# The place of the product with ones inside a group of causal attention

## Chip, cores, metric

One core of a Trainium2 chip runs the whole program. The metric is device time in microseconds of one execution; lower is better. TensorE (PE) multiplies, ScalarE (ACT) applies functions, VectorE (DVE) reduces and copies, GpSimd (POOL) and SyncE (SP) mostly start transfers.

## What is computed

Eight sequences of 1024 tokens with 512 features pass through causal attention with 16 heads of 32, a residual layer norm, and a feed-forward layer that sends each token to one of eight experts, with another residual layer norm. The part that matters here is the attention:

```python
attn = jnp.einsum('bhqd,bhkd->bhqk', Q, K) * scale
attn = jnp.where(causal, attn, -jnp.inf)
probs = jax.nn.softmax(attn, axis=-1)
y = jnp.einsum('bhqk,bhkd->bhqd', probs, V)
y = y.transpose(0, 2, 1, 3).reshape(Bx, Sx, Dm)
return y @ W_O.T
```

## The kernel before

The attention runs as a loop over the eight batches (numbered from 0). A batch is done in four *units* of four heads, u = 0 to 3 (line 1015). A unit makes the transposed scores, keys on the partitions and queries in columns, in twelve *groups* (`SCORE_GROUPS`, line 364): a half of 512 queries with a block of 128 keys. The first half has four key blocks, the second eight. On the diagonal only the columns from the block on are wanted, so tiles are 512, 384, 256 or 128 columns wide (scores compute at least 256).

Four things happen to a group. `score_tile` (line 928) makes one tile per head into one of two banks, `score[h % 2]`; on the diagonal a second matmul adds a mask. ScalarE takes the exponential of each tile into `probs` (line 628), in order of the heads. `weigh(u, j, False)` (line 943) multiplies the four probability tiles with the values and adds into bank `y_ps`. `weigh(u, j, True)` multiplies the same tiles with ones and adds into bank `den_ps`, which gives the sums for the softmax. Each `weigh` is four matmuls, one for each head, each with 32 output rows at its own place of the array (`tile_position`), and shows as eight records. `weigh` with ones ends by counting up `probs_used`: the probabilities of this group may be overwritten, and after the last group of a half VectorE may copy `y_ps` (line 706) and transpose `den_ps` (line 714).

A score tile waits until the exponential of the tile two before it, which had its bank, is done (line 934). The product with values waits for all four exponentials of its group (line 951), and at the first group of a half for the copy of `y_ps`; the product with ones waits at the first group of a half for the transposition of `den_ps`.

PE executes in the order in which the program issues. The order of a *slot* j of a unit is a list of entries with weights (lines 1024 to 1030): the score tiles of group j (weight 1 each), the two products of group j - 1 (weight 4 each), and, for units 0 and 1 and j below 8, one or two third parts of a projection for unit u + 2 (`project`, four matmuls each, weight 4). The loop behind it (lines 1031 to 1038) issues the entries, and after each one as many of the slot's maxima tiles (`max_tile(u + 1, i)`, line 907) as the passed share of the weights asks for:

```python
for do, share in work:
    do()
    passed += share
    upto = len(maxed) * passed // total
    for i in maxed[laid:upto]:
        max_tile(u + 1, i)
    laid = upto
```

The maxima tiles compute scores of the next unit a first time, with queries on the partitions, and VectorE reduces each to its row maxima (line 682), which later keep the exponentials in range. There are 38 in a unit. They are issued in slots 2 to 9 of unit 0 and in slots 0 to 8 of units 1 and 2; unit 3 has none, as no unit follows, and instead has the first output projections behind slots 8, 9 and 10 (line 1047). After slot 11 both products of the last group follow (lines 1050 and 1051). Then come the rest of the output projection, the layer norm, the routing, and the values and first projections of the next batch. After the eight batches a second part computes the experts.

Of the kernel before, what the change touches and what calls it, by code (L numbers as in the profile page):

```python
# [146 lines left out]
def attend(nc, region_end, xt, xt_raw, x_t, x_rows, router_w_t, router_b, w_qk_parts, w_vo, dispatched):  # L147

    with ExitStack() as ctx:
        def sb(name, shape, dt=F32):  # L150
            return ctx.enter_context(nc.sbuf_tensor(name, shape, dt))
# [19 lines left out]
        sums = sb("sums", [P, BANK])  # L171
# [166 lines left out]
        def column(kb, t):  # L338

            return max(kb * P - t * BANK, 0)  # L340
# [3 lines left out]
        def pieces(j):  # L344

            return range((3 * j + 1) // 2, (3 * (j + 1) + 1) // 2) if j < 8 else ()
# [9 lines left out]
        def maxima(u, j):  # L356

            begin, end = MAX_GROUPS[u > 0]
            if not begin <= j < end or u + 1 == UNITS:
                return []  # L360
            return list(range(MTILES * (j - begin) // (end - begin), MTILES * (j + 1 - begin) // (end - begin)))
# [489 lines left out]
        def _(pe):  # L851
# [12 lines left out]
            def project(b, u, i, cs):  # L864

                o, t = divmod(i, HALVES)
                bank, _ = place_of(b, ("p", u, i))
                if 0 in cs:
                    begin(b, ("p", u, i))
                    if t == 0:  # L870
                        turn = tile_turn(b, u)
                        pe.wait_ge(w_in[o].sem, w_in[o].early(16) if b is None else w_in[o].at(b, 16 * turn))
                for c in cs:
                    k, (ws, xs) = c // 3, MM3[c % 3]
                    mm = nc.tensor.matmul(proj[bank][:, :], w_qk[:, o, ws, k, :], xt[:, xs, k, t * BANK:(t + 1) * BANK],  # L875
                                          start=c == 0, stop=c == 3 * KT - 1)
                if ALL[-1] in cs:
                    mm.then_inc(proj_full[bank].sem, 1)
# [23 lines left out]
            def one_pass(b, last):  # L902
                def stacks_ready(turns):
                    for s in range(2):
                        stacked(pe, b, s, 2 * turns)

                def max_tile(u, i):

                    qb, heads, j, cols, diag = MAX_TILES[i]
                    n = MTILES * u + i  # L910
                    bank = max_bank(u, i)
                    free = max_free[n % 2]
                    pe.wait_ge(free.sem, free.at(b, n // 2 if u else max(n // 2 - 1, 0)))
                    if n == 2:
                        pe.wait_ge(exp_done.sem, exp_done.at(b, 0))
                    for place, h in enumerate(heads):

                        to = min(place * cols + max(cols, 256), BANK)
                        mm = nc.tensor.matmul(bank[:, place * cols:to], q_st[u % SETS][0:3 * DH, h, qb * P:(qb + 1) * P],  # L919
                                              k_st[u % SETS][0:3 * DH, h, j * BANK:j * BANK + to - place * cols],  # L920
                                              start=True, stop=True, skip_group_check=True)
                    if diag is not None:
                        for place in range(len(heads)):
                            mm = nc.tensor.matmul(bank[:, place * cols + diag:place * cols + diag + P], ident_b[:, :], mask_qk[:, :],  # L924
                                                  start=False, stop=True, skip_group_check=True)
                    mm.then_inc(max_full.sem, 1)

                def score_tile(u, j, h):

                    t, kb = SCORE_GROUPS[j]  # L930
                    i = STILES * u + 4 * j + h
                    c = column(kb, t)
                    c0 = min(c, BANK - 256)
                    pe.wait_ge(exp_done.sem, exp_done.at(b, max(i - 1, 0)))
                    mm = nc.tensor.matmul(score[h % 2][:, c0:BANK], k_st[u % SETS][0:3 * DH + 1, h, kb * P:(kb + 1) * P],  # L935
                                          q_st[u % SETS][0:3 * DH + 1, h, t * BANK + c0:(t + 1) * BANK],
                                          start=True, stop=True)
                    if kb * P >= t * BANK:
                        mm = nc.tensor.matmul(score[h % 2][:, c:c + P], ident_b[:, :], mask_kq[:, :],  # L939
                                              start=False, stop=True, skip_group_check=True)  # L940
                    mm.then_inc(score_full.sem, 1)

                def weigh(u, j, sums_too):

                    t, kb = SCORE_GROUPS[j]
                    n = GROUPS * u + j
                    last = kb == (t + 1) * BANK // P - 1
                    c = column(kb, t)
                    half = HALVES * u + t
                    if not sums_too:  # L950
                        pe.wait_ge(exp_done.sem, exp_done.at(b, 4 * (n + 1)))
                    if kb == 0:
                        free = sums_copied if sums_too else y_copied
                        pe.wait_ge(free.sem, free.at(b, half))
                    for h in range(4):
                        head = 4 * u + h
                        mm = nc.tensor.matmul((den_ps if sums_too else y_ps)[DH * h:DH * (h + 1), c:BANK],  # L957
                                              ones_f[:, :] if sums_too else v[:, kb, head * DH:(head + 1) * DH],
                                              probs[:, 4 * (n % 2) + h, c:BANK], start=kb == 0, stop=last,
                                              tile_position=(0, DH * h), skip_group_check=True)  # L960
                    if sums_too:
                        mm.then_inc(probs_used.sem, 1)
# [52 lines left out]
                for u in range(UNITS):  # L1015
                    for j in range(GROUPS):
                        made = list(pieces(j)) if u + 2 < UNITS else []
                        maxed = maxima(u, j)
                        if maxed and maxed[0] == 0:
                            stacks_ready(u + 1)  # L1020
                        if j == 0:
                            pe.wait_ge(neg_in.sem, neg_in.at(b, 16 * (u + 1)))

                        work = [(lambda p=p: project(b, u + 2, p // 3, third(p % 3)), 4) for p in made]
                        tile = [(lambda h=h: score_tile(u, j, h), 1) for h in range(4)]
                        if j:
                            sums, products = [[(lambda sums_too=s: weigh(u, j - 1, sums_too), 4)] for s in (True, False)]
                        else:
                            sums, products = [], []
                        work = work[0:1] + tile[0:2] + products + tile[2:3] + work[1:2] + tile[3:4] + sums  # L1030
                        total, passed, laid = sum(w for _, w in work), 0, 0
                        for do, share in work:
                            do()
# [5 lines that stand above are left out]
                        if u == 0 and j == 0:  # L1039
                            wait_job(pe, b, proj_free, ("v", ROWT - 2))  # L1040
                            wait_job(pe, b, proj_free, ("v", ROWT - 1))

                            pe.wait_ge(dest_ready.sem, dest_ready.at(b, 0))
                        if u == UNITS - 1 and j in O_GROUP:
                            if j == min(O_GROUP):
                                pe.wait_ge(wo_in.sem, wo_in.at(b, 16))
                            output(O_GROUP[j])
                        if u + 1 < UNITS and j == MAX_GROUPS[u > 0][1]:
                            transpose_max(u + 1)
                    weigh(u, GROUPS - 1, False)  # L1050
                    weigh(u, GROUPS - 1, True)
# [26 lines left out]
            with pe.Fori(0, BATCHES - 1) as b:  # L1078
                one_pass(b, False)
            one_pass(BATCHES - 1, True)  # L1080

def run_experts(nc, region_end, expert_w_t, expert_b, dispatched, unread, out):
# [371 lines left out]
```

## Time and profile before

| | us |
|---|---|
| time, median of 3 runs | 2852.84 (2844.24 to 2852.90) |
| time of the profiled execution | 2848.66 |
| its span, first to last instruction | 2846.7 |
| PE busy in it | 2628.6 (92%) |
| VectorE busy | 1406.3 (49%) |
| ScalarE busy | 1031.2 (36%) |
| mean granted clock of TensorE | 0.976 |

A row of a timeline gives a start, a duration and what ran; the durations of matmuls have a modelled end and overlap, so distances between starts are what is read. A batch takes about 306 us, of which the four units are some 220. Waits are times in which an engine stood idle, with the instruction that released it.

### The profile page before, as it was taken

To read this page: it belongs to the slowest core of one execution; us is meant where nothing else is said; L and a number is where in the kernel's file an instruction comes from. 1 tells how busy PE (TensorE), PEld (TensorE's weight loads), DVE (VectorE), ACT (ScalarE), POOL (GpSimd) and SP (SyncE) were. 2 spreads that over 40 slices of the span, in tenths; PEclk is the share of its full clock that TensorE was granted. 3 is DMA by queue.
4 is the path that set the end of the run, shared out by engine and by line. 5 is a ranking of instruction groups with operands and counts; after the bars stand their busy time and mean duration, and the time that the engine had idled before them with its cause. 6 is when DMAs were issued, how large, how long until landed. Compare 5 with 4: busy or idle time off the path is not lost. (4 is left out here: it accounts for less than half of the span.)

```text
span 2846.7 us, 50650 instructions
## 1 busy us (share of the span) xinstructions
PE 2628.6 (92%) x16384; PEld 1611.7 (57%) x16385; DVE 1406.3 (49%) x2587; ACT 1031.2 (36%) x2089; POOL 659.0 (23%) x1022
## 2 busy tenths in 40 slices
PE   3999999999999999999999999999999999917997
PEld 2654665447554755466545755475546654516886
DVE  2565345534554356534563545336543565336665
ACT  2235423441345223432344134522443244414333
POOL 2111131113111221113121311122112310133665
PEclk9999999999999999999999999999999999958999
DMA  8422152314331242215231433134221421035443
GB/s 289 118 73 77 57 164 63 102 50 127 107 93 50 69 148 71 92 39 158 71 94 53 134 98 97 49 83 139 70 94 43 140 70 61 23 122 176 149 147 112
DMA packets 130993, 282.84 MB, mean 99 GB/s; under 512 B 33026, under 2 KB 42242, under 8 KB 128452
## 3 DMA queue, kind: packets, MB, share of 16 engines
q1 hardware_dynamic: 100920, 208.62, 24.2%
q0 software_dynamic: 28304, 70.64, 8.3%
q8 instruction: 140, 2.29, 0.3%
q14 instruction: 93, 0.76, 0.1%
q10 hardware_dynamic: 1536, 0.53, 0.1%
HBM read 133.04 MB, written 47.53 MB: 63 GB/s over the span
## 5 line engine op out<-in xcount | busy, mean ns | idle before, releaser
L628 ACT ACTIVATE probs<-score 128x512 f32<-128x512 f32 (+3 forms) x1536 | 690.1, 489 | 880.6 <-PE score L939 556.3
L682 DVE TENSOR_REDUCE tile_max<-maxp 128x1 f32<-128x512 f32 (+3 forms) x1072 | 680.6, 658 | 488.0 <-PE maxp L924 351.8
L935 PE MATMUL score<-q_stack,k_stack 97*128 97x512 f32 (+2 forms) x1536 | 549.8, 411 | 17.0 <-ACT probs L628 15.6
L875 PE MATMUL proj<-xt,w_qk 128*128 128x512 f32 x1536 | 461.3, 415 | 63.9 <-DMA w_qk<-w_qk_parts 49.7
L919 PE MATMUL maxp<-k_stack,q_stack 96*128 96x512 f32 (+2 forms) x1360 | 463.1, 393 | 11.9 <-DVE tile_max L682 10.3
L919 PEld LDWEIGHTS maxp<-k_stack,q_stack 96*128 96x128 f32 x1360 | 238.1, 191 | 307.9 <-issue 228.9
L935 PEld LDWEIGHTS score<-q_stack,k_stack 97*128 97x128 f32 x1536 | 290.8, 195 | 195.6 <-ACT probs L628 177.2
L875 PEld LDWEIGHTS proj<-xt,w_qk 128*128 128x128 f32 x1536 | 282.5, 194 | 121.5 <-DMA w_qk<-w_qk_parts 49.4
L957 PE MATMUL y_ps<-probs,v 128*32 128x512 f32 (+3 forms) x3072 | 330.0, 502 | 9.1 <-DVE rows L706 8.0
L957 PE MATMUL den_ps<-probs,ones_f 128*32 128x512 f32 (+3 forms) x3072 | 326.5, 497 | 0.0
L378 POOL DMA_DIRECT2D q_stack<-parts x256 | 126.7, 503 | 534.1 <-DVE parts L669 532.1
L939 PE MATMUL score<-mask_kq,ident_b 128*128 128x128 bf16 x1024 | 237.1, 232 | 0.0
L378 POOL DMA_DIRECT2D k_stack<-parts x256 | 125.5, 497 | 481.1 <-DVE parts L669 418.4
L532 POOL TENSOR_TENSOR parts<-rows,parts 128x512 fp32r<-128x512 f32 x64 | 75.8, 1191 | 603.5 <-ACT parts L602 603.5
L1399 PE MATMUL ye_ps<-weight,xt_tile 128*128 x864 | 214.8, 398 | 0.0
L888 PE MATMUL proj<-q_stack,xt 128*128 128x512 f32 x768 | 204.0, 406 | 0.0
L978 PE MATMUL proj<-q_stack,parts 128*128 128x512 f32 x768 | 192.8, 400 | 6.4 <-DVE rows L732 4.1
L1399 PEld LDWEIGHTS ye_ps<-weight,xt_tile 128*128 128x128 f32 x864 | 164.3, 190 | 36.1
L570 ACT ACTIVATE parts<-proj 128x512 fp32r<-128x512 f32 x128 | 76.7, 599 | 271.9 <-PE proj L875 263.9
L706 DVE COPY rows<-y_ps 128x512 f32<-128x512 f32 x64 | 44.0, 688 | 263.0 <-PE den_ps L957 263.0
L978 PEld LDWEIGHTS proj<-q_stack,parts 128*128 128x128 f32 x768 | 139.8, 188 | 56.9 <-issue 22.7
L888 PEld LDWEIGHTS proj<-q_stack,xt 128*128 128x128 f32 x768 | 148.8, 196 | 30.2
(139 smaller groups left out, 2288.4 us busy)
## 6 DMA issues: line engine op xcount, KB each, us to landing
w_qk<-w_qk_parts SPq DMA_DIRECT2D x64, 512.0 KB, 3.6
q_stack<-w_vo_parts SPq DMA_DIRECT2D x16, 2048.0 KB, 7.9
q_stack<-parts SPq DMA_DIRECT2D x512, 64.0 KB, 2.4
k_stack<-parts SPq DMA_DIRECT2D x512, 64.0 KB, 2.3
got<-dispatched SPq DMA_DIRECT2D x75, 257.0 KB, 2.7
xt_raw<-x_t SPq DMA_DIRECT2D x32, 512.0 KB, 4.3
q_stack<-parts POOLq DMA_DIRECT2D x256, 64.0 KB, 2.4
k_stack<-parts POOLq DMA_DIRECT2D x256, 64.0 KB, 2.3
```

The source lines that it names most:

```text
L378: eng.dma_start(dst[DH * block_row:DH * (block_row + 1), h, t * BANK:(t + 1) * BANK].bitcast(F32), parts[DH * h:DH * (h + 1), t, part, :]. ...
L570: nc.scalar.activation(parts[:, t, HI, :], bank[:, :], ACT.Copy).then_inc(part_high.sem, 1)
L628: nc.scalar.activation(probs[:, 4 * (n % 2) + h, c:BANK], score[h % 2][:, c:BANK], ACT.Exp, scale=SCALE).then_inc(exp_done.sem, 1)
L682: nc.vector.tensor_reduce(tile_max[:, j, heads[0]:heads[-1] + 1, qb], tiles, AX.X, ALU.max)\
L875: mm = nc.tensor.matmul(proj[bank][:, :], w_qk[:, o, ws, k, :], xt[:, xs, k, t * BANK:(t + 1) * BANK], start=c == 0, stop=c == 3 * KT - 1)
L888: mm = nc.tensor.matmul(proj[bank][:, :], xt[:, xs, k, tb * P:(tb + 1) * P], wv[:, ws, k, :], start=c == 0, stop=c == 3 * KT - 1)
L919: mm = nc.tensor.matmul(bank[:, place * cols:to], q_st[u % SETS][0:3 * DH, h, qb * P:(qb + 1) * P], k_st[u % SETS][0:3 * DH, h, j * BANK:j ...
L935: mm = nc.tensor.matmul(score[h % 2][:, c0:BANK], k_st[u % SETS][0:3 * DH + 1, h, kb * P:(kb + 1) * P], q_st[u % SETS][0:3 * DH + 1, h, t ...
L939: mm = nc.tensor.matmul(score[h % 2][:, c:c + P], ident_b[:, :], mask_kq[:, :], start=False, stop=True, skip_group_check=True)
L957: mm = nc.tensor.matmul((den_ps if sums_too else y_ps)[DH * h:DH * (h + 1), c:BANK], ones_f[:, :] if sums_too else v[:, kb, head * DH:(hea ...
L978: mm = nc.tensor.matmul(bank[:, :], parts[:, tb % 2, ys, g * P:(g + 1) * P], wo[:, ws, g, :], start=c == 0, stop=c == 3 * UNITS - 1)
L1399: mm = nc.tensor.matmul(y_ps[s][:, :], xt[:, s % 2, xs, k * P:(k + 1) * P], weight[:, ws, bass.ds(e * (KT * D) + k * D, D)], start=False, ...
```

## The change

Before, the product of group j - 1 with ones is the last entry of the list of slot j. After, it is an entry of its own directly behind the product with values, in the middle of the list. Number, operands, weights and waits of the matmuls are the same, and the loop that lays maxima tiles after every entry is unchanged.

```diff
                         if j:
-                            sums, products = [[(lambda sums_too=s: weigh(u, j - 1, sums_too), 4)] for s in (True, False)]
+                            products = [(lambda sums_too=s: weigh(u, j - 1, sums_too), 4) for s in (False, True)]
                         else:
-                            sums, products = [], []
-                        work = work[0:1] + tile[0:2] + products + tile[2:3] + work[1:2] + tile[3:4] + sums
+                            products = []
+                        work = work[0:1] + tile[0:2] + products + tile[2:3] + work[1:2] + tile[3:4]
```

## Rows read from the trace of the kernel before

**Rows 1.** The page's first part: busy time, share and instructions of each engine.

```profile
PE 2628.6 (92%) x16384; PEld 1611.7 (57%) x16385; DVE 1406.3 (49%) x2587; ACT 1031.2 (36%) x2089; POOL 659.0 (23%) x1022
```

**Rows 2.** Waits of PE: waiting line, releaser: us in total, times, longest us.

```profile
PE score L935 <- ACT probs L628: 15.6, 49, 0.5
...
PE maxp L919 <- DVE tile_max L682: 10.3, 13, 1.2
PE y_ps L957 <- DVE rows L706: 8.0, 15, 0.9
```

**Rows 3.** Timeline of PE, end of unit 2, batch 1: start, duration, what.

```profile
587.85 0.64 PE L957 MATMUL y_ps<-probs,v 128*32 128x256 f32 x8
588.42 0.38 PE L935 MATMUL score<-q_stack,k_stack 97*128 97x256 f32 x1
588.65 0.23 PE L939 MATMUL score<-mask_kq,ident_b 128*128 128x128 bf16 x1
588.69 0.36 PE L935 MATMUL score<-q_stack,k_stack 97*128 97x256 f32 x1
588.89 0.23 PE L939 MATMUL score<-mask_kq,ident_b 128*128 128x128 bf16 x1
589.05 0.64 PE L957 MATMUL den_ps<-probs,ones_f 128*32 128x256 f32 x8
589.51 0.41 PE L957 MATMUL y_ps<-probs,v 128*32 128x128 f32 x8
```

**Rows 4.** Timeline of PE, unit 3, slot 5, batch 1.

```profile
604.85 1.06 PE L957 MATMUL y_ps<-probs,v 128*32 128x512 f32 x8
605.85 0.73 PE L935 MATMUL score<-q_stack,k_stack 97*128 97x512 f32 x2
606.51 1.06 PE L957 MATMUL den_ps<-probs,ones_f 128*32 128x512 f32 x8
```

**Rows 5.** Timeline of all engines, unit 3, slot 4, batch 1.

```profile
601.50 0.73 PE L935 MATMUL score<-q_stack,k_stack 97*128 97x512 f32 x2
602.04 2.27 ACT L628 ACTIVATE probs<-score 128x512 f32<-128x512 f32 x4 [0.72 <-PE score L935]
...
602.69 0.99 PE L935 MATMUL score<-q_stack,k_stack 97*128 97x512 f32 x2
603.17 0.19 PEld L935 LDWEIGHTS score<-q_stack,k_stack 97*128 97x128 f32 x1 [0.30 <-ACT probs L628]
603.61 0.43 PE L957 MATMUL den_ps<-probs,ones_f 128*32 128x128 f32 x8
```

**Rows 6.** Timeline of PE, unit 2, slots 5 and 6, batch 2.

```profile
867.45 1.07 PE L957 MATMUL y_ps<-probs,v 128*32 128x512 f32 x8 [0.87 <-DVE rows L706]
...
870.76 0.73 PE L919 MATMUL maxp<-k_stack,q_stack 96*128 96x512 f32 x2
871.33 0.63 PE L935 MATMUL score<-q_stack,k_stack 97*128 97x512 f32 x2
871.89 1.06 PE L957 MATMUL y_ps<-probs,v 128*32 128x512 f32 x8
```

**Rows 7.** Timelines of ScalarE and of PE's weight loads, end of unit 2, batch 1.

```profile
588.91 0.52 ACT L628 ACTIVATE probs<-score 128x128 f32<-128x128 f32 x2 [0.68 <-PE score L939]
...
589.49 0.16 PEld L957 LDWEIGHTS y_ps<-probs,v 128*32 128x32 f32 x8 [0.28 <-ACT probs L628]
```

**Rows 8.** Timeline of PE, a projection piece in unit 0, batch 1.

```profile
426.67 1.21 PE L875 MATMUL proj<-xt,w_qk 128*128 128x512 f32 x4
```

**Rows 9.** Timeline of VectorE, unit 3, batch 1.

```profile
604.71 0.71 DVE L714 STREAM_TRANSPOSE sums<-den_ps 128x512 f32<-128x512 f32 x1
```

**Rows 10.** Timeline of PE, unit 2, slots 5 and 6, batch 1.

```profile
560.55 1.94 PE L957 MATMUL y_ps<-probs,v 128*32 128x512 f32 x8 [0.87 <-DVE rows L706]
...
566.59 1.06 PE L957 MATMUL y_ps<-probs,v 128*32 128x512 f32 x8
```

**Rows 11.** Busy time by stretch: PE, PEld, DVE, ACT, POOL, clock, DMA, GB/s.

```profile
560.50:564.00 3.50, 3.44 (x14) 1.59 (x15) 1.13 (x2) 0.08 (x1) 0.95 (x1) 0.52 0.00 0
```

## The prediction

> **What bounds the kernel now.** I read four views: busy time by engine, the waits of the matmul engine, the timeline of one batch's attention units, and the same timeline for the exponentials and the maxima's reduction. The first shows PE busy for 92% of the span [rows 1]. The second says how tight that is: in the whole run, score tiles wait 15.6 us for exponentials, maxima 10.3 us for their reduction, value products 8.0 us for the copy that frees their bank [rows 2]. So the four units of a batch run at PE's pace, every engine beside it has room, and a slot gets longer or shorter only by what PE's own sequence costs or by a new wait in it.
>
> Shorthand for one slot (a pass of the loop over j): t0 to t3 are its score tiles, Y and D the products of the group before with the values and with ones, m a maxima tile, P a projection piece. Before, a slot is P t0 t1 Y t2 P t3 D; after, P t0 t1 Y D t2 P t3. Units 2 and 3 have no P; unit 3 has no m.
>
> **Which D really lands behind its Y.** The loop lays maxima tiles after every entry of its list, in proportion to the weights passed. Y and D stay two entries of weight 4. In a slot of unit 2 (weights 1, 1, 4, 4, 1, 1) half of the maxima are due once Y is out, so the order is Y m m D. Going through all slots: a D is adjacent to its Y only where no maxima are due, in slots 1, 10, 11 of unit 0, 9 to 11 of units 1 and 2, and 1 to 11 of unit 3. That is 20 of 44 per batch. Four of these (slot 11 of each unit) win nothing net, because the old order ended with D Y D in one piece and the new one ends with Y D, t2, t3, Y D. Net: 16 joins per batch, 128 in the run. In the other 24 slots D moves but both sides of it stay full-array matmuls.
>
> **What a join saves.** A product uses four column strips of 32; score tiles and maxima use all 128 columns. In unit 2's end, a score follows a mask matmul after 0.04 us, but a product follows one after 0.16: 0.12 to go in [rows 3]. A 256-wide product takes 0.57 when a score follows and 0.46 when a product follows: 0.11 to come out [rows 3]. A join therefore saves 0.23; 128 x 0.23 = 29 us. Joined 512-wide products are nowhere in the trace of before. Bounds: 0.11 (the exit alone) to 0.33 (with the 0.10 by which the score after a product takes longer than the next one: a pair of scores is 0.66 [rows 4], of which the second is 0.33 with the way in). That is 14 to 42 us; I take 0.23, from the nearest row.
>
> **What moving D uncovers.** There are two score banks, so t0 of a slot waits for the exponential of the previous t2, and t1 for that of t3. D stood exactly in this gap. In unit 3 this turnaround can be read where the quads around it are short: t0 at 601.50, its exponential from 602.04, t2 released at 602.69; the next tile's weights load at 603.17; the product follows at 603.61 [rows 5]. So a tile starts 1.19 after its bank's last one, its partner 1.67 after that one, and the product comes 0.44 behind the partner.
>
> - Bare boundary, 512-wide tiles (into slots 6, 7, 8 of unit 3). Before, a slot is 2 x 1.66 = 3.32 [rows 4]. After: t2 at 0, t1 of the next slot at 1.67, Y at 2.11, and Y with D 1.00 + 1.00 - 0.11 = 1.89 (the way in is in the 0.44): 4.00. Net 0.68 longer, or 0.91 before the join's 0.23 is counted. 3 x 0.91 = 2.7 us per batch.
> - One m left at the boundary, 512-wide tiles (into slot 8 of units 0 and 1, slots 6 to 8 of unit 2). A pair of scores after a maxima tile is 0.56, a pair of maxima 0.57 [rows 6]; with the 0.10 of a first tile taken off, and the way in off the last, each is 0.23. The t2 here follows m, so the turnaround is 1.09; PE has t2, t3, m = 0.69 to do: 0.40 idle. t1 may go at 1.57, against 1.09 + 0.33: 0.15 more, and 0.10 because its weights load in the open after a wait. 0.65 each, 5 x 0.65 = 3.2.
> - Sixteen boundaries with narrower tiles or more m (into slots 2 to 5 of unit 3; 2, 3, 5, 9, 10, 11 of unit 2; 9 to 11 of units 0 and 1). Narrow end: for 128-wide tiles at 588.42, both exponentials are used by 589.49 [rows 3, 7], 1.07 after t2, which leaves about 0.3. Where a stall exists today, it is subtracted. I take 0.32 each: 5.1 per batch.
> - A boundary with a P has a row of 1.21 us of matmuls in it [rows 8], longer than any gap above. Nothing there: 0.
>
> Sum 11.0 per batch, 88 in eight. Bounds: 35 (the three bare ones at 0.91, the sixteen at 0.1, nothing where an m stands) to 112 (3 x 0.91, 5 x 0.65, 16 x 0.5).
>
> **The end of a unit.** The last Y needs all four exponentials of slot 11. Today D stands before it from 589.05, and the wait ends inside that cover, at 589.49 [rows 3, 7]. After, Y is what follows t3 and would start at 589.05: 0.44 idle, 4 x 8 x 0.44 = 14 us. Bounds 10 and 18.
>
> **What else moves.** D is four products (eight records) and one increment; it issues no DMA and passes only PE's queue. Its increment comes earlier for the probability buffers (their wait is already met, as the score tile that precedes it comes after D in both orders) and for VectorE's copy. The copy can free Y's bank sooner, and spread maxima wait less: of the 10.3 + 8.0 us [rows 2] I take 12 back, bounds 0 and 18. The first D of a half now needs the transposed sums sooner. In unit 3 that transpose starts at 604.71 and takes 0.71, ending at 605.42 [rows 9]; Y starts at 604.85 [rows 4], and a joined D 0.89 later, at 605.74: hidden by 0.3; it would cost up to 0.7 in eight batches if the copy came later.
>
> **Sum.** 88 + 14 - 29 - 12 = +61 us. Made against the profiled execution: 2848.66 (2846.7 span and 2 around it) + 61 = 2910. The median of the shown runs, 2852.84, lies 4 us above that execution, within their spread.
>
> **Rivals.**
> 1. Faster: the way in and out of the column strips rules, and the uncovered turnaround is absorbed. Place: the bare boundaries of unit 3. It decides if a score tile could follow its bank's last one in the 0.56 (0.33 + 0.23) of PE work there. For it: the 0.23 is in clear rows, and ScalarE is idle for nearly two thirds of the span [rows 1]. Against it: 1.19 is measured with ScalarE idle beforehand [rows 5], so it is latency, not load. Time: 2848.66 - 29 - 12 = 2808. If the change put every D behind its Y, 352 x 0.23 = 81 would come off, 2768; the weights of the loop exclude it. The Trainium skill, TensorEngine Tiling (Array Packing), section Tiling Modes, has a rule for this rival: changing the tiling mode, not just the tile, drains the engine. The 0.12 and 0.11 agree with it; by that rule alone the change wins.
> 2. No change: only unit 3's boundaries open up (into slots 2 to 8: 3 x 0.91 and 4 at about 0.4, so 4.3 us per batch, 35 in all) while the m of the other units covers. 35 + 14 - 29 - 12 = +8, 2857. For it: at those places today no wait shows. Against it: an m is 0.23 and the hole 0.6.
> 3. The clock falls as well. In batch 1 the Y of slot 5 in unit 2 follows 0.87 us of idle, the granted clock over the next stretch is 0.52 of full, between its two levels of 1.2 and 2.4 GHz, and Y to Y takes 6.04 us [rows 10, 11]; in batch 2, after the same 0.87, it holds and takes 4.44 [rows 6]. A fall costs 1.6 us. After, idle of 0.5 to 0.8 us comes every 4 to 5 us in units 2 and 3. At three falls per batch more, 24 x 1.6 = 38: 2948.
>
> **How the numbers follow.** Forecast (turnaround uncovered, clock mostly held) 0.67; faster 0.09; no change 0.07; with clock falls 0.17. The measurement tells 0.3%, about 9 us, from no change. Slower: 0.67 + 0.17 = 0.84; same 0.07; faster 0.09. Range: low, stalls and ends at their lower bounds, 35 + 10 - 29 - 12 = +4, 2853, which takes in the no-change case; high, the case with clock falls at 2948, or without them 112 + 18 - 29 = +101, 2950: 2952. Left out: the faster rival, and a tail above of about 0.08.
>
> **What would show each step.** Right: Y and D adjacent in slots 1 to 11 of unit 3 and only there in full, m between them in unit 2; slots 6 and 7 of unit 3 near 4.0 us; score tiles' wait for exponentials near 90 us instead of 15.6; the last Y of each unit with 0.4 idle before it; PE's busy time down and its span up. Wrong: unit 3's slots near 3.1 us (rival 1), unit 2's slots unchanged (rival 2), or more stretches at the lower clock (rival 3).

## The result: slower by 1.45%

The changed kernel takes 2894.86 us (median of 4 runs, 2885.64 to 2898.92) against 2852.87: the ratio is 1.0145, with a 95% interval of 1.0128 to 1.0161. That is 42 us more, where the forecast was 61. The execution that was profiled is the longest of the four, 2898.92 with a span of 2897.0; its span is 50.3 us above that of before.

Where the 50 us lie can be read from the starts of the score tiles: the distance from a unit's first score to the next unit's first, and in unit 3 to its last one, mean over the eight batches. In the order of the units it was 60.88, 57.36, 51.32 and 44.11 us; it is 61.37, 58.71, 53.80 and 45.81. That is 6.0 us per batch, 48 in all. What lies between the batches and around them makes the other two.

The waits of PE after the change (waiting line, releaser: us, times, longest), to be held against [rows 2]:

```profile
PE score L935 <- ACT probs L628: 38.5, 144, 0.5
...
PE y_ps L957 <- ACT probs L628: 11.8, 32, 0.4
PE maxp L919 <- DVE tile_max L682: 5.3, 13, 0.8
PE y_ps L957 <- DVE rows L706: 2.6, 8, 0.4
```

Score tiles wait longer and more often (15.6 us in 49 times before), the product with values has a new wait of 0.37 us in each of the 32 units, and the waits of maxima and for the copy fell from 18.3 to 7.9 us. With one wait of 1.0 us that the products had for exponentials before, these sum to 23 us more, not 50. PE's busy time rose by 28 us:

```profile
PE 2656.9 (92%) x16384; PEld 1648.2 (57%) x16385; DVE 1406.5 (49%) x2587; ACT 1029.1 (36%) x2089; POOL 661.8 (23%) x1022
```

That was 2628.6 [rows 1], and a part of the rise is idle time too. A wait in this view is counted from the modelled end of the matmul before it, and that end lies after the moment at which the next could have started: the pair of scores at 616.12 below lasts 0.73, while without a wait the next pair follows after 0.57 (601.40 to 601.97 in the run with four banks and products last). The rest counts as busy. The timeline shows all of it. PE in unit 3, slots 5 to 7, batch 1, the answer to [rows 4]:

```profile
614.27 1.06 PE L957 MATMUL y_ps<-probs,v 128*32 128x512 f32 x8
615.15 1.04 PE L957 MATMUL den_ps<-probs,ones_f 128*32 128x512 f32 x8
616.12 0.73 PE L935 MATMUL score<-q_stack,k_stack 97*128 97x512 f32 x2
617.31 0.99 PE L935 MATMUL score<-q_stack,k_stack 97*128 97x512 f32 x2 [0.45 <-ACT probs L628]
618.23 1.06 PE L957 MATMUL y_ps<-probs,v 128*32 128x512 f32 x8
619.11 1.04 PE L957 MATMUL den_ps<-probs,ones_f 128*32 128x512 f32 x8
```

And ScalarE's row for the four tiles that start at 616.12:

```profile
616.66 2.27 ACT L628 ACTIVATE probs<-score 128x512 f32<-128x512 f32 x4 [1.68 <-PE score L935]
```

Y to D is 0.88 and D to the score 0.97, 1.85 in all, where they were 1.00 each: the join works. But t0 of the next slot starts 1.19 us after t2 instead of after the 0.56 of PE's own work, and Y follows 0.92 behind t0 instead of 0.66. The slot is 3.96 us instead of 3.32. ScalarE, for its part, stands idle for 1.68 us during Y and D and then has four exponentials in a row: before, they came in pairs with a product beside each pair.

A boundary with one maxima tile left, PE in unit 2, slot 6, batch 1 (a tile on the diagonal has a second row, L924, its mask):

```profile
573.67 1.07 PE L957 MATMUL y_ps<-probs,v 128*32 128x512 f32 x8
574.67 0.67 PE L919 MATMUL maxp<-k_stack,q_stack 96*128 96x512 f32 x2
575.18 0.23 PE L924 MATMUL maxp<-mask_qk,ident_b 128*128 128x128 bf16 x1
575.35 1.06 PE L957 MATMUL den_ps<-probs,ones_f 128*32 128x512 f32 x8
576.34 0.44 PE L919 MATMUL maxp<-k_stack,q_stack 96*128 96x384 f32 x1
576.62 0.23 PE L924 MATMUL maxp<-mask_qk,ident_b 128*128 128x128 bf16 x1
576.66 0.71 PE L935 MATMUL score<-q_stack,k_stack 97*128 97x512 f32 x2
577.21 0.33 PE L919 MATMUL maxp<-k_stack,q_stack 96*128 96x384 f32 x1
577.39 0.23 PE L924 MATMUL maxp<-mask_qk,ident_b 128*128 128x128 bf16 x1
577.83 0.99 PE L935 MATMUL score<-q_stack,k_stack 97*128 97x512 f32 x2 [0.22 <-ACT probs L628]
```

Two maxima tiles stand between Y and D, so nothing is joined; Y and D are 1.00 and 0.99 as before. The pair of scores at 577.83 comes 1.17 after that at 576.66. And the end of a unit, PE in unit 2, the answer to [rows 3]:

```profile
597.53 0.36 PE L935 MATMUL score<-q_stack,k_stack 97*128 97x256 f32 x1
597.74 0.23 PE L939 MATMUL score<-mask_kq,ident_b 128*128 128x128 bf16 x1
598.33 0.43 PE L957 MATMUL y_ps<-probs,v 128*32 128x128 f32 x8 [0.37 <-ACT probs L628]
598.58 0.40 PE L957 MATMUL den_ps<-probs,ones_f 128*32 128x128 f32 x8
```

From the last mask to Y it was 0.16 to the product that stood there [rows 3]; now, to Y, it is 0.59.

### The profile page after: what moved, and what is told of

It is laid out like the page before. It is cut to its first block and busy times, and to the rows that moved or that the text cites. A ratio compares the mean times of both kernels' runs of the same rounds, so it can differ in the third digit from the quotient of the medians.

```text
span 2897.0 us, 50650 instructions
## 1 busy us (share of the span) xinstructions
PE 2656.9 (92%) x16384; PEld 1648.2 (57%) x16385; DVE 1406.5 (49%) x2587; ACT 1029.1 (36%) x2089; POOL 661.8 (23%) x1022
## 5 line engine op out<-in xcount | busy, mean ns | idle before, releaser
L935 PE MATMUL score<-q_stack,k_stack 97*128 97x512 f32 (+2 forms) x1536 | 575.7, 417 | 41.8 <-ACT probs L628 38.5
L888 PE MATMUL proj<-q_stack,xt 128*128 128x512 f32 x768 | 210.8, 417 | 0.0
L732 DVE TENSOR_TENSOR rows<-proj,xt_raw 128x512 f32<-128x512 f32 x64 | 44.2, 691 | 250.7 <-PE proj L978 250.7
```

The costliest lines, as they stand in the source:

```text
L888: mm = nc.tensor.matmul(proj[bank][:, :], xt[:, xs, k, tb * P:(tb + 1) * P], wv[:, ws, k, :], start=c == 0, stop=c == 3 * KT - 1)
```

## Experiments

Lengths of units below are sums over the slots of each slot's median over the batches, so that a single stretch at TensorE's lower clock doesn't enter. Where half of the batches or more have one in the same slot, it does: the 53.8 of the change is 53.0 at the upper level (slot 5, four batches of eight), the 47.0 of the old slot 11 is 45.4, and unit 2 is about 51.1 in both spread runs (slot 8) and 51.0 with the spread in slots 1 to 6 (slot 2). Unit 3 is counted up to its last score; where the products stand last, 0.4 us more than before lies behind that. Before: 60.9, 57.4, 50.8, 43.9. Times and ratios are against the kernel before on the same chip.

| kernel | us | ratio (95%) | units 0 to 3, us |
|---|---|---|---|
| the change | 2894.9 | 1.0145 (1.0128 to 1.0161) | 61.4, 58.7, 53.8, 45.8 |
| unit 3 alone | 2858.0 | 1.0023 (1.0014 to 1.0033) | 60.9, 57.4, 50.8, 45.8 |
| units 0 to 2 alone | 2882.2 | 1.0107 (1.0083 to 1.0131) | 61.4, 58.7, 53.1, 43.9 |
| change, four banks in unit 3 | 2873.2 | 1.0074 (1.0054 to 1.0094) | 61.4, 58.7, 53.0, 42.3 |
| change, one entry | 2936.4 | 1.0306 (1.0286 to 1.0326) | 62.7, 57.9, 56.1, 45.8 |
| change, old slot 11 | 2882.6 | 1.0107 (1.0090 to 1.0124) | 61.1, 58.3, 52.6, 47.0 |
| old order, four banks | 2839.3 | 0.9955 (0.9941 to 0.9969) | 60.9, 57.4, 50.8, 42.8 |
| unit 3: four banks, products last | 2806.0 | 0.9836 (0.9820 to 0.9853) | 60.9, 57.4, 50.8, 38.8 |
| spread | 2859.6 | 1.0034 (1.0021 to 1.0046) | 62.0, 56.0, 51.9, 43.9 |
| spread and unit 3 | 2821.5 | 0.9905 (0.9872 to 0.9937) | 62.0, 56.0, 52.7, 38.8 |
| spread in slots 1 to 6, unit 3 | 2799.8 | 0.9821 (0.9797 to 0.9845) | 60.2, 56.1, 52.5, 38.8 |
| the same in units 0, 1, unit 3 | 2791.6 | 0.9794 (0.9778 to 0.9811) | 60.2, 56.1, 50.8, 38.8 |

**The two halves of the change.** Unit 3 alone:

```diff
+                        if u == UNITS - 1:
+                            products, sums = products + sums, []
                         work = work[0:1] + tile[0:2] + products + tile[2:3] + work[1:2] + tile[3:4] + sums
```

> The order of the change in unit 3 alone (bare boundaries, all eleven products joined), the old order in units 0 to 2. Turnaround theory: unit 3 pays as in the changed kernel's trace, 1.9 us per batch, +15 us in eight batches, about 2868; slots 6 and 7 of unit 3 near 3.96 us, units 0 to 2 as before. Rival, joined products are slower in themselves: the loss per slot is the same for all widths and shows between the starts of Y and of the score after D, not as a wait. Rival, the drain is all that counts: 10 joins x 8 x 0.23 = 18 us less than before, 2834.

Units 0 to 2 alone have `u < UNITS - 1` there.

> The order of the change in units 0 to 2, the old one in unit 3. Turnaround theory: 0.5 + 1.3 + 3.0 = 4.8 us per batch, +38 us, about 2891; with the run of unit 3 alone it adds up to the whole change's +42 to +53. Rival, the clock: the two halves don't add up, as falls come where idle collects.

Measured 2858.0 and 2882.2. The slots are as expected to 0.02 us: unit 3 is 1.92 us longer per batch in the one, slots 6 and 7 are 3.96, and the other units are as before; in the other run it is the reverse. In time the two give 5 and 29 us, 35 of the 42, a gap inside the intervals. They don't show it alike, though: 15 us expected of unit 3, 5 measured. The granted clock has a share in that:

```profile
core 0: 2854.2 us, clock 0.979
```

Against 0.976 of 2846.7 us before, and with only two levels, this execution spent about 120 us at the lower one and not 137 (twice the missing share of the span). 17 us less at half speed are some 8 us, and 15 less 8 comes near the 7.5 by which its span grew. The other executions agree: the ten of this run have a median clock of 0.977, the thirteen of before beside them 0.973, which is some 11 us by the same working. Why fewer stretches fell here is not settled.

**Is it the turnaround, or the join itself?** In unit 3 the banks of the maxima are unused. The changed kernel with its score tiles spread over all four (not shown: the exponential and the matmuls take their bank from `score_bank`):

```diff
+        def score_bank(u, h):
+            return (score + maxp)[h] if u == UNITS - 1 else score[h % 2]
 ...
-                    pe.wait_ge(exp_done.sem, exp_done.at(b, max(i - 1, 0)))
+                    ago = 4 if u == UNITS - 1 and (j or h > 1) else 2
+                    pe.wait_ge(exp_done.sem, exp_done.at(b, max(i - ago + 1, 0)))
```

> The changed kernel, but unit 3 spreads its four score tiles over four banks (the two of the maxima stand unused there), so a score tile waits for the exponential of the tile four before it and the boundary is never exposed. Turnaround theory: in unit 3 the waits go and the joins stay: slots 6 and 7 from 3.96 to about 3.32 - 0.34 = 2.98, unit 3 some 4.3 us shorter than in the changed kernel, 34 us in all, about 2861, and unit 3 shorter than before the change. Rival, joined products are slower in themselves: unit 3 stays near 45.8 us and the time near 2895.

Measured 2873.2; unit 3 is 42.3 us, 3.5 shorter than in the changed kernel and 1.6 shorter than before. The joined products are not slow in themselves. But slots 6 and 7 are 3.53, not 2.98, and the time is 12 us above the 2861 expected. PE there, with t2 and t3 now in the banks named `maxp`:

```profile
614.17 0.63 PE L941 MATMUL score<-q_stack,k_stack 97*128 97x512 f32 x2
615.27 1.06 PE L963 MATMUL y_ps<-probs,v 128*32 128x512 f32 x8 [0.47 <-ACT probs L632]
616.16 1.04 PE L963 MATMUL den_ps<-probs,ones_f 128*32 128x512 f32 x8
617.13 0.73 PE L941 MATMUL maxp<-q_stack,k_stack 97*128 97x512 f32 x2
```

and its waits:

```profile
PE y_ps L963 <- ACT probs L632: 31.4, 80, 0.6
...
PE score L941 <- ACT probs L632: 17.5, 80, 0.4
```

The score tiles no longer wait at the boundary, and the wait went to the next in line: Y, which needs the exponential of the t3 of its group, with only t0 and t1 between. This second dependency had been hidden behind the first, and I had missed it for these slots.

**Both dependencies out of the way.** Unit 3 with four banks and its products after all four tiles, units 0 to 2 in the old order; and as a control the four banks with the old order everywhere. The first one's order:

```diff
-                        work = work[0:1] + tile[0:2] + products + tile[2:3] + work[1:2] + tile[3:4] + sums
+                        if u == UNITS - 1:
+                            work = tile + products + sums
+                        else:
+                            work = work[0:1] + tile[0:2] + products + tile[2:3] + work[1:2] + tile[3:4] + sums
```

> Units 0 to 2 in the old order; unit 3 with four score banks and t0 t1 t2 t3 Y D, so Y D stand between the last score tile and the next slot's first, and Y needs exponentials that ended a whole Y D earlier. Turnaround theory: no wait in either place, slots 6 and 7 at 0.33 + 3 x 0.23 + 1.89 = 2.9 instead of 3.32, 0.41 in each of the ten joined slots and the 1.5 of waits at the start of unit 3: some 4.5 us per batch, 36 us, about 2817. Rival, four banks without a join give all of it: slots stay at 3.3.

> The old order everywhere; unit 3 with four score banks. Theory that the join makes the gain of unit 3: only the waits at its start go (0.65, 0.57 and 0.32 in slots 0, 1 and 4, as the timeline of before has them), about 1.5 to 2 us per batch, 12 to 16 us: 2838; slots 6 and 7 stay at 3.32. Rival, four banks alone make it: 2806 and slots near 2.98.

2806.0 and 2839.3, where 2817 and 2838 were forecast. PE of the first, slot 6 and the start of 7:

```profile
601.40 0.73 PE L941 MATMUL score<-q_stack,k_stack 97*128 97x512 f32 x2
601.97 0.62 PE L941 MATMUL maxp<-q_stack,k_stack 97*128 97x512 f32 x2
602.52 1.06 PE L963 MATMUL y_ps<-probs,v 128*32 128x512 f32 x8
603.41 1.04 PE L963 MATMUL den_ps<-probs,ones_f 128*32 128x512 f32 x8
604.38 0.50 PE L941 MATMUL score<-q_stack,k_stack 97*128 97x512 f32 x1
```

No wait, and the slot is 2.98. In the control slots 6 and 7 stay at 3.32; PE there:

```profile
603.54 0.73 PE L941 MATMUL score<-q_stack,k_stack 97*128 97x512 f32 x2
604.21 1.06 PE L963 MATMUL y_ps<-probs,v 128*32 128x512 f32 x8
605.20 0.73 PE L941 MATMUL maxp<-q_stack,k_stack 97*128 97x512 f32 x2
605.87 1.06 PE L963 MATMUL den_ps<-probs,ones_f 128*32 128x512 f32 x8
606.86 0.73 PE L941 MATMUL score<-q_stack,k_stack 97*128 97x512 f32 x2
```

So with no wait in either, the join and what goes with it (one score less behind a product) are worth 0.34 us in a 512-wide slot. Of the 46 us that the first run gains, 14 are the banks and 32 the joins. By the traces it is less: from unit 3's first score to what follows its last product it is 45.3 us before, 44.2 in the control and 40.6 here, 9 and 29 us in eight batches; the rest is the difference between executions.

**Joins beside maxima.** The changed kernel with both products as one entry of the list:

```diff
-                            products = [(lambda sums_too=s: weigh(u, j - 1, sums_too), 4) for s in (False, True)]
+                            products = [(lambda: (weigh(u, j - 1, False), weigh(u, j - 1, True)), 8)]
```

> The changed kernel with the two products as one entry of the list, so no maxima tile comes between them: all 44 pairs of a batch joined. Turnaround theory with a join worth 0.23: 24 more joins x 8 x 0.23 = 44 us less than the changed kernel, about 2851, less what three maxima in a row wait for their two banks (up to 0.5 in some 12 slots of a batch, up to 48 us): 2851 to 2895, with unit 2's waits of maxima up. Rival, a join is worth nothing beside full-array neighbours: 2895 or above.

Measured 2936.4, 41 us above the upper expectation. Its waits of maxima were 5.3 us in the changed kernel:

```profile
PE maxp L919 <- DVE tile_max L682: 55.3, 118, 0.9
```

The maxima that stood between Y and D now come in threes behind D and wait for VectorE; as above, the wait view shows less than there is. Where they don't wait, a join shows its worth: slots 1 and 2 of unit 1 are 0.28 and 0.25 shorter than in the changed kernel. The next run spreads them instead:

```diff
+                        if j and maxed:
+                            work = [(do, 1) for do, _ in work]
+                            products, sums = [(do, 0) for do, _ in products + sums], []
                         work = work[0:1] + tile[0:2] + products + tile[2:3] + work[1:2] + tile[3:4] + sums
```

> The old order where a slot has no maxima (all of unit 3 too); in the 24 slots with maxima the two products are joined behind t1 with weight 0 and every other entry has weight 1, so the maxima spread over the score tiles and projection pieces: in unit 2 about t0 m t1 m Y D t2 m t3 m. Turnaround theory: the join is worth 0.25 to 0.37 as in the slots of the joined-entry run that don't wait for maxima, 24 x 8 x 0.3 = 58 us; the boundary is covered by two m or a P, which leaves some 0.2 in about 10 slots of a batch, 16 us: about 2811. Rival, the joined-entry run was slow because of the joins: 2930 or so again, without waits for maxima.

Measured 2859.6, not 2811. Unit 1 is 1.3 us shorter per batch, slot 3 of unit 0 by 0.50, slot 5 of unit 2 by 0.88; but slot 7 of unit 0 is 1.6 longer and slots 7 and 8 of unit 2 by 1.1 and 0.9. In the two slots 7 the maxima meet VectorE's division (lines 719 to 725). Slot 8 of unit 2 is only 0.1 longer at the upper clock; in four of the eight batches the clock fell in it, which adds 1.6, and the 0.9 is the middle between the two. Batch 1, slot 7 of unit 2, one row each of GpSimd, VectorE and PE:

```profile
574.25 2.37 POOL L475 TENSOR_TENSOR xt<-xt_raw,xt 128x1024 fp32r<-128x1024 f32 x1 [7.48 <-ACT xt L559]
...
574.39 2.78 DVE L725 TENSOR_TENSOR rows<-rows,sums 128x512 f32<-128x512 f32 x1
...
577.69 0.50 PE L919 MATMUL maxp<-k_stack,q_stack 96*128 96x512 f32 x1 [1.40 <-DVE tile_max L682]
```

> Both of the two before: joined products with spread maxima in units 0 to 2, four banks with Y D last in unit 3. Turnaround theory: the two add, about 2852 - 42 - 36 = 2775. Rival, the clock: less idle in one place shifts falls into another and the sum falls short by more than 10 us.

The run with both has 2821.5: the two gains and losses add to 2851.7 + 8 - 46 = 2814, to 8 us; the 2775 was the sum of two forecasts of which one had failed. Without the spread in slots 7 to 9 (`if 0 < j < 7 and maxed`):

> The run with both, but joined products with spread maxima only in slots 1 to 6 of units 0 to 2; slots 7 and 8, where maxima waited for their reduction behind VectorE's division, and 9 keep the old order. Theory that those waits belong to slots 7 and 8: units 0 to 2 keep the 3.4 us per batch that slots 1 to 6 had won, 27 us less than the run with unit 3 alone, about 2779. Rival, the wait only moves with the maxima (they come earlier, so the same division meets others): 2806 or above, and the waits of maxima stay near 50 us.

2799.8, between the two: unit 0 is 0.6 and unit 1 1.3 us shorter than before, but in unit 2 the wait stays in slot 7, and in the profiled execution slot 2 is 1.9 us longer, of which 1.6 is the lower clock in five batches of eight. So both theories fail in part: the waits of maxima fell from 51.5 us in the spread run to 35.2, and did not go. With `u < 2 and` in front, and so the old order in unit 2:

> As the run before with spread maxima in slots 1 to 6, but in units 0 and 1 alone; unit 2 in the old order, unit 3 with four banks and Y D last. Theory that joins pay wherever the maxima's reduction keeps up: units 0 and 1 are 0.6 and 1.3 us per batch shorter than before as in that run, unit 2 is back at 50.8, unit 3 at 38.8: 7 us per batch less than before, 56 in all, about 2797 without, and some 2790 with, the fewer stretches at the lower clock in unit 2. Rival, the gain of units 0 and 1 only hands the waits on to unit 2: 2806.

2791.6 us: units 0 and 1 keep their gain and unit 2 is back at 50.8. This is the fastest kernel of the study, 2.1% under the kernel before.

**The end of a unit by itself.** The changed kernel with the old order in slot 11 (`if j < GROUPS - 1: products, sums = products + sums, []`):

> The changed kernel with the old order in slot 11 alone, so D of group 10 again stands before the unit's last Y. Turnaround theory: the last Y's wait for exponentials (11.8 us, 32 times) goes, 0.45 in units 1 to 3, 8 x 3 x 0.45 = 11 us less than the changed kernel, about 2884; no joins are lost, as D Y D stand together. Rival, the last Y's wait is hidden by what follows: no difference.

2882.6, 12 us less than the change, as forecast; slots 11 of units 1 to 3 lose their 0.43 again. (Unit 3's length in this run's row comes from slot 1, which in five of eight batches ran partly at the lower clock.)

## Why the prediction was right, step by step

**The joins.** The count holds: Y and D stand together in the slots named and have maxima between them in the others. The size was a little low: 1.00 + 1.00 became 0.88 + 0.97, 0.15 out and with the 0.12 to go in 0.27 per join, not 0.23: 35 us instead of 29. The one-entry run's 0.25 and 0.28 agree.

**The turnaround.** 1.19 after a product is what the timeline after shows, in every 512-wide slot of unit 3; the medians from t2 to t0 behind an m are 1.08 to 1.17 where 1.09 was taken. Slots 6 and 7 of unit 3 are 3.96 against the 4.0 of the working: 0.64 longer, or 0.91 without the join's 0.27, as forecast. At the five boundaries with one m the next t0 comes 0.37 to 0.41 us later behind its m than a t0 does without a wait, and the Y after it 0.14 to 0.36 later than before; together that is 3.2 us per batch, the 3.2 of the working. The sixteen narrower boundaries were taken at 0.32 each, and nothing here measures them apart from what came back in their slots.

**The whole.** At the upper clock the units grow by 0.5, 1.3, 2.2 and 1.9 us, 6.0 per batch or 48 in all, where 61 was forecast. Of the 13 us between, 6 are the joins and 2 the ends; the other 5 lie in the sixteen narrower boundaries or in waits that went with the change, which no run separates. The measured 42 is lower by another 6, which is less than executions of either kernel differ.

**The end of a unit.** 0.44 forecast; 0.43 more from the last mask to Y, 0.37 in the wait view, and 12 us in the run that takes it away, where 14 were in the sum.

**Copies and maxima.** 12 us were to come back; the waits fell by 10.4. As with the scores, that view shows less than there is: slot 2 of unit 2, in which nothing is joined, is 0.62 us shorter with its wait for maxima gone. How much came back in all is not measured apart.

**The rivals.** The first, that the way in and out rules, holds as a mechanism but not as a sum: the joins are real, and 2806 against the control's 2839 shows what they give when nothing is uncovered. The second fell: units 0 to 2 alone cost 1.07%. The third, falls of the clock, didn't come on top of the change: the profiled execution has

```profile
core 0: 2897.0 us, clock 0.973
```

against 0.976, but the other three executions of the change have 0.976, 0.978 and 0.981, and those of before in the later runs 0.970 to 0.978. In the units of the two profiled executions the clock fell as often, in four batches of eight in unit 2 against three before and in unit 3 in none against one; the 20 us more that the change's spent at the lower clock lie outside the units. The execution-to-execution spread (13 us in the four runs of either kernel) is larger than the gap between 42 and 50, and in the change it goes with the clock: 2898.9, 2896.2, 2893.5 and 2885.6 us at 0.973, 0.976, 0.978 and 0.981.

**Two signs failed.** The score tiles' wait was to be "near 90 us" and is 38.5, and PE's busy time was to go down and rose by 28 us. The lengthening is there, but the view credits an engine's pipelined tail as busy, so busy time and waits are the wrong views to read a gap of half a microsecond from. That the time fell into the range says little by itself, as the range began at 2853, at no change; it is the slots that bear the mechanism out.

## What to carry to other kernels

A matmul that sits between two others may be there as cover: before moving it, list for each buffer how long its turnaround is (here 1.19 us from a score to the next one in its bank) and add up what the new order leaves between. Making the order cheaper for the engine pays where it doesn't wait afterwards; here a join that cost a slot 0.64 us still cost it 0.21 with two more banks, and gained 0.34 once the products also stood behind all four tiles. And where a loop places work by the weights of a list, a change of one entry moves everything that is placed by it.

## What was not expected of the hardware

VectorE's multiplication of two SBUF operands (line 725) takes 0.69 us; when it started while GpSimd's 2.37 us subtraction was running, it ended 0.55 after that one did, 2.78 us in the rows shown. The mean of the 64 is 771 ns before, 693 after the change and 921 in the spread run, by where it happens to meet GpSimd: seven of the 64 do so before and in the spread run. The changed kernel shows the reverse. There seven multiplications start 0.12 to 0.14 us ahead of the subtraction, keep their 0.69, and the subtraction takes 2.78:

```profile
579.15 0.69 DVE L725 TENSOR_TENSOR rows<-rows,sums 128x512 f32<-128x512 f32 x1
...
579.29 2.78 POOL L475 TENSOR_TENSOR xt<-xt_raw,xt 128x1024 fp32r<-128x1024 f32 x1 [8.26 <-ACT xt L559]
```

The Trainium skill, SBUF — State Buffer, section SBUF: two separate sides, says that VectorE with two SBUF inputs and GpSimd reading SBUF share a port pair that the first to start holds for its whole instruction; the rows agree, in both directions.
